# Rearranging one steady turn of a routed attention and expert kernel on TensorE, ScalarE and VectorE

## The diff under test

The lists of the steady turn are rearranged on three engines. On TensorE the places of the expert products, of the second and third pair's scores, of the values, of `turn_norm`, of `rank` and of the projections move, and the first hidden product of a turn (`first_hidden`) comes ahead of the first pair's scores. On ScalarE the second norm's guess, `token_rows`, the softmax, the score evictions, the projections' evictions and `gate_exps` move. On VectorE `first_residual` moves ahead of the sum of expert 1, and `choose` with `block_decays` ahead of the sums of experts 3 and 4. Two waits are added or moved for the new order. The two products with the identity that turn the shared rows are marked as transposes.

```diff
@@ -736,16 +736,16 @@
                 in_turn(before and head_norm(b - 1))
                 in_turn(ahead and token_norm(b + 2), chain_starts(b))
                 expert(0)
+                in_turn(before and first_residual(b - 1))
                 expert(1)
-                in_turn(before and first_residual(b - 1))
                 expert(2)
                 in_turn(before and second_norm(b - 1), ahead and gate_shift(b + 2))
+                in_turn(ahead and choose(b + 2), following and block_decays(b + 1))
                 expert(3)
                 expert(4)
-                in_turn(ahead and choose(b + 2), following and block_decays(b + 1))
+                if following:
+                    block_queries(b + 1)
                 expert(5)
-                if following:
-                    block_queries(b + 1)
                 expert(6)
                 half_state(b)
                 expert(7)
@@ -984,6 +984,8 @@
 
             def turned_norm(b):
                 act.wait_ge(*xm_mm.after(b, "xm"))
+                if not is_last(b):
+                    act.wait_ge(*hid_mm.before(b, EXPERTS[-1]))
                 a.activation(expert_tokens(b)[:], OUT[:, S:2 * S], ACT.Copy).then_inc(xm_in.sem, 1)
 
             def half_keys(b):
@@ -1034,59 +1036,59 @@
                 if before:
                     outputs(b - 1)
                 values(b, range(0, 1))
+                values(b, range(1, 2))
                 turned_places(b)
-                values(b, range(1, 2))
                 if following:
                     gathered(b + 1)
+                    shared_tokens(b + 1)
                 values(b, range(2, NP))
-                if following:
-                    projected(b + 1, 0)
                 if before:
                     head_guess(b - 1)
                 if following:
-                    shared_tokens(b + 1)
-                score_rows(b, 0)
-                expert(0)
+                    gate_exps(b + 1)
                 if ahead:
                     rstd_guess(b + 2, 0)
                 if following:
+                    projected(b + 1, 0)
+                expert(0)
+                score_rows(b, 0)
+                expert(1)
+                if following:
                     projected(b + 1, 1)
-                expert(1)
                 if before:
                     turned_out(b - 1)
-                if following:
-                    gate_exps(b + 1)
+                expert(2)
+                if following:
                     projected(b + 1, 2)
-                expert(2)
-                if following:
-                    decay_logs(b + 1)
                 if ahead:
                     turned_tokens(b + 2)
-                expert(3)
-                score_rows(b, 1)
+                if following:
+                    decay_logs(b + 1)
                 if before:
                     rstd_guess(b - 1, 1)
+                if ahead:
+                    token_rows(b + 2)
+                expert(3)
                 if following:
                     decays(b + 1)
                 if ahead:
-                    token_rows(b + 2)
+                    gate_softmax(b + 2)
                 expert(4)
-                if ahead:
-                    gate_softmax(b + 2)
+                score_rows(b, 1)
+                half_keys(b)
                 expert(5)
                 expert(6)
-                half_keys(b)
-                score_rows(b, 2)
                 expert(7)
                 if before:
                     turned_norm(b - 1)
+                score_rows(b, 2)
                 attended(b)
                 memory_rows(b)
                 if before:
                     turned_weights(b - 1)
                 if following:
+                    reaching_queries(b + 1)
                     own_blocks(b + 1)
-                    reaching_queries(b + 1)
                     near_scores(b + 1)
 
             def epilogue(b):
@@ -1182,9 +1184,11 @@
                         s = mm(bank[rows, n * P:(n + 1) * P], w, unit_tokens(p, u), start=True, stop=True)
                 s.then_inc(qkz_mm.sem, 1)
 
-            def values(b, pairs):
+            def values(b, pairs, late):
 
                 for p in pairs:
+                    if p == 1 and late:
+                        pe.wait_ge(*acc_done.after(b - 2, "x1"))
                     if p == 2:
                         pe.wait_ge(*v_in.after(b, PAIRS[0]))
                     for u in range(2):
@@ -1321,7 +1325,7 @@
                 pe.wait_ge(*av_in.after(b, "shared"))
                 for t in range(T):
                     mm(OUT[:, t * DV:(t + 1) * DV], shT[:, t * P:(t + 1) * P], ident, start=(t == 0), stop=False,
-                       skip_group_check=True)
+                       skip_group_check=True, is_transpose=True)
                 pe.wait_ge(*turn_in.after(b, "t1"))
                 pe.wait_ge(*mem_in.after(b, "om"))
                 for t in range(T):
@@ -1362,6 +1366,12 @@
                 elif e >= 3:
                     pe.wait_ge(*acc_done.after(b, EXPERTS[e - 3]))
                 mm(hid_bank(b, e)[:, 0:S], W1[:, e, :], expert_tokens(b)[:], start=True, stop=True).then_inc(hid_mm.sem, 1)
+
+            def first_hidden(b):
+
+                pe.wait_ge(*v_in.after(b, PAIRS[-1]))
+                pe.wait_ge(*turn_in.after(b, "t1"))
+                hidden(b - 2, 0)
 
             def turn_weights(b):
 
@@ -1416,54 +1426,49 @@
                     if late:
                         hidden_and_y(b - 2, e)
 
-                values(b, range(0, 1))
+                values(b, range(0, 1), late)
+                values(b, range(1, 2), late)
                 turn_places(b)
+                if following:
+                    gather(b + 1)
+                values(b, range(2, NP), late)
+                if following:
+                    project(b + 1, 0)
                 if late:
-                    pe.wait_ge(*acc_done.after(b - 2, "x1"))
-                values(b, range(1, 2))
-                if following:
-                    gather(b + 1)
-                values(b, range(2, NP))
-                if following:
-                    project(b + 1, 0)
+                    first_hidden(b)
                 pair_scores(b, 0)
-
-                pe.wait_ge(*v_in.after(b, PAIRS[-1]))
-                pe.wait_ge(*turn_in.after(b, "t1"))
-                if late:
-                    hidden(b - 2, 0)
                 if following:
                     project(b + 1, 1)
                 expert(0)
                 if before:
                     turn_out(b - 1)
+                expert(1)
                 if following:
                     project(b + 1, 2)
-                expert(1)
                 if ahead:
                     turn_tokens(b + 2)
                 if before:
                     project_out(b - 1)
                 expert(2)
-                pair_scores(b, 1)
                 if ahead:
                     token_rows(b + 2)
+                pair_scores(b, 1)
                 expert(3)
                 expert(4)
+                if before:
+                    turn_norm(b - 1)
+                cross_state(b, following)
+                pair_scores(b, 2)
                 expert(5)
-                pair_scores(b, 2)
-                cross_state(b, following)
                 expert(6)
                 cross_values(b)
-                if before:
-                    turn_norm(b - 1)
                 expert(7)
-                if ahead:
-                    rank(b + 2)
                 if before:
                     score_experts(b - 1)
                 attend(b, late)
                 turn_memories(b)
+                if ahead:
+                    rank(b + 2)
                 if before:
                     turn_weights(b - 1)
                 token_out(b)
```

More of the change, by code:

```diff
@@ L738, in iteration @@
                 expert(0)
+                in_turn(before and first_residual(b - 1))
                 expert(1)
-                in_turn(before and first_residual(b - 1))
                 expert(2)
                 in_turn(before and second_norm(b - 1), ahead and gate_shift(b + 2))
+                in_turn(ahead and choose(b + 2), following and block_decays(b + 1))
                 expert(3)
                 expert(4)
-                in_turn(ahead and choose(b + 2), following and block_decays(b + 1))
-                expert(5)
                 if following:
                     block_queries(b + 1)
+                expert(5)
                 expert(6)
@@ L1052, in iteration @@
                 if following:
+                    projected(b + 1, 0)
[3 more added lines that the diff above has]
+                if following:
                     projected(b + 1, 1)
-                expert(1)
                 if before:
                     turned_out(b - 1)
-                if following:
-                    gate_exps(b + 1)
-                    projected(b + 1, 2)
                 expert(2)
                 if following:
-                    decay_logs(b + 1)
```

(22 more changed lines are left out.)

## What the kernel has to compute

```python
x = x + attn(layernorm(x))      # per sequence: a softmax gate keeps 2 of 4 memories for each token,
                                # each memory takes the last 128 of its tokens (capacity 0.5 * 256),
                                # gated linear attention with 4 heads runs over each memory and over
                                # the whole sequence (shared), the results are summed, normed by
                                # head, multiplied with silu(x @ w_g), and projected by w_o
x = x + ffn(layernorm(x))       # scores = x @ W_gate + b_gate; the raw values of the top 2 of 8 weigh
                                # relu(x @ W1[e] + b1[e]) @ W2[e] + b2[e], all 8 experts computed
```

## The kernel as it stood

| | |
|---|---|
| median of 3 runs | 323.11 us (322.08 to 326.55) |
| profiled execution | 322.7 us, span 320.7 us |
| TensorE (PE) busy | 269.2 us, 84% |
| VectorE (DVE) busy | 242.5 us, 76% |
| ScalarE (ACT) busy | 184.1 us, 57% |
| GpSimd (POOL) busy | 49.6 us, 15% |
| chain that ended last | PE 42%, DVE 26%, ACT 13%, issue 12%, DMA 3% |
| mean granted TensorE clock | 0.979 |

### Profiler output for the unedited kernel

The page is one execution under the profiler, slowest core; times in us unless marked ns, Lnnn a source line. Parts: engine busy times, 40 slices in busy tenths (PEclk is TensorE's granted clock), DMA queues, the critical chain, the costliest instruction groups (busy, mean ns, idle before and its releaser), DMA issues.

```text
span 320.7 us, 13166 instructions
## 1 busy us (share of the span) xinstructions
PE 269.2 (84%) x5114; PEld 208.4 (65%) x5114; DVE 242.5 (76%) x962; ACT 184.1 (57%) x506; POOL 49.6 (15%) x47
## 2 busy tenths in 40 slices
PE   0566897796869978999889988998998999889895
PEld 0435465564656767768676777676876787778674
DVE  3453982998399849997899869986999499843774
ACT  2216268377447873678547954777376837534442
POOL 8121042022102210024002300221002300000000
PEclk9999597999899999999999999999999999999999
DMA  7600000000000000000000000000000000000000
GB/s 226 200 1 3 0 2 2 5 0 2 7 1 2 2 4 3 19 0 0 0 16 0 0 0 16 0 0 0 0 16 3 5 2 18 5 5 18 0 16 17
DMA packets 4757, 4.97 MB, mean 15 GB/s; under 512 B 224, under 2 KB 4448, under 8 KB 4592
## 3 DMA queue, kind: packets, MB, share of 16 engines
q1 hardware_dynamic: 4720, 4.46, 4.6%
HBM read 3.41 MB, written 1.05 MB: 14 GB/s over the span
## 4 chain that ended last, share of the span: by engine, by line
PE 42%; DVE 26%; ACT 13%; issue 12%; DMA 3%; DVEq 1%; SPq 1%; POOL 0%; ACTq 0%
PE bank L1364 5%; PE bank L1387 4%; PE bank L1329 4%; PE bank L1255 4%; PE bank L1154 4%; DVE acc L514 4%; PE bank L1225 3%; ACT scores L954 3%; PE bank L1182 3%; DMA wts<-late_dram 3%; PE bank L1241 2%; DVE ke L563 2%; DVE sg L523 2%; DVE cp L532 1%; DVE pq L574 1%
## 5 line engine op out<-in xcount | busy, mean ns | idle before, releaser
L1387 PE MATMUL bank<-wts,hid 128*128 128x128 f32 x256 | 40.7, 281 | 4.7 <-ACT hid L962 4.4
L1387 PEld LDWEIGHTS bank<-wts,hid 128*128 128x128 f32 x256 | 36.9, 191 | 12.0 <-ACT hid L962 8.7
L1364 PE MATMUL bank<-xmT,wts 128*128 128x256 f32 x112 | 36.6, 410 | 4.2 <-DVE acc L514 3.6
L962 ACT ACTIVATE hid<-bank,wts 128x256 f32<-128x256 f32 x64 | 30.1, 476 | 17.1 <-PE bank L1364 17.0
L514 DVE SCALAR_TENSOR_TENSOR acc<-bank,ew,acc 128x128 f32<-128x128 f32 x112 | 33.9, 344 | 7.0 <-PE bank L1387 5.4
L798 POOL TENSOR_TENSOR keepw<-keep,rwf 128x1024 f32<-128x1024 f32 x8 | 16.2, 2022 | 137.1 <-PE bank L1164 132.6
L954 ACT ACTIVATE scores<-bank 128x512 f32<-128x512 f32 x48 | 25.9, 594 | 11.2 <-PE bank L1255 11.2
L1255 PE MATMUL bank<-qx,kc 64*32 64x128 f32 x576 | 28.9, 283 | 1.0 <-issue 0.6
L574 DVE TENSOR_TENSOR pq<-ke,qT 128x48 f32<-128x48 f32 (+3 forms) x64 | 23.7, 380 | 0.0
L1364 PEld LDWEIGHTS bank<-xmT,wts 128*128 128x128 f32 x112 | 17.1, 190 | 9.6 <-DVE acc L514 4.9
L1241 PE MATMUL bank<-qx,km 64*16 64x32 f32 (+2 forms) x1152 | 21.1, 195 | 1.6 <-issue 1.5
(11 more groups left out here) (176 smaller groups left out, 634.2 us busy)
## 6 DMA issues: line engine op xcount, KB each, us to landing
wts<-late_dram SPq DMA_DIRECT2D x1, 1677.5 KB, 9.1
x_sb<-x_dram SPq DMA_DIRECT2D x1, 896.0 KB, 11.4
out_dram<-acc SPq DMA_DIRECT2D x7, 128.0 KB, 1.8
cst<-early_dram SPq DMA_DIRECT2D x1, 440.0 KB, 4.3
x_sb<-x_dram SPq DMA_DIRECT2D x1, 128.0 KB, 2.2
b<-b_dram SPq DMA_DIRECT2D x1, 128.0 KB, 3.8
out_dram<-acc_last SPq DMA_DIRECT2D x1, 128.0 KB, 1.8
dw<-decay_dram SPq DMA_DIRECT2D x1, 60.0 KB, 3.3
```

The lines of the kernel that those rows point to most:

```text
L962: a.activation(hid[:, e % 2, :], hid_bank(b, e)[:, 0:S], ACT.Relu, bias=b1[:, e:e + 1]).then_inc(hid_in.sem, 1)
L1364: mm(hid_bank(b, e)[:, 0:S], W1[:, e, :], expert_tokens(b)[:], start=True, stop=True).then_inc(hid_mm.sem, 1)
L1387: s = mm(y_bank(b, e)[:, t * D:(t + 1) * D], hid[:, e % 2, t * P:(t + 1) * P], W2[:, e, :], start=True, stop=True)
```

## A guess before measuring

The prediction took TensorE, with VectorE nearly in step, to bound the steady turn. Per turn 2.1 - 1.2 + 0.3 + 0.5 - 0.4 gave 1.3 us; six turns gave 7.8 us, so 323.1 became 315.3 us, range 310 to 322 us.

## On the chip

Change in run time: -4.0%.

The kernel after takes 311.23 us (310.24 to 311.51, 4 runs) against 324.83 us for the kernel before, run beside it. The ratio is 0.960, with a 95% interval of 0.9545 to 0.9659. The profiled execution took 310.24 us, with a span of 308.4 us (320.7 us before).

What follows compares the result with a forecast made beforehand.

Steps and rivals of the forecast that it cites:

- the single pass: Shared rows on TensorE, 0.68 us as four instructions: half as many should save about 0.3 us a turn.
- What bounds the turn: Steady turn of 34.38 us: TensorE leaves only 2.7 us, the most any new order can return there; both engines nearly in step.
- The wait for the guess goes: VectorE's wait for the second norm's guess, standing late on ScalarE, goes: 2.1 us a turn.
- The new wait for the first residual: VectorE will wait 1 to 1.8 us for the first residual's product, which moves later; counted as about 1.2 us.
- The late eviction of the first projection: First projection's eviction stands behind the first norm's guess and delays the next projection: a loss of about 0.4 us a turn.
- The wait for the expert weights: `rank` moves into TensorE's 0.7 us wait for the expert weights: 0.5 us a turn gained.
- The sum: For a turn, the gains less the new wait and the late eviction: 1.3 us.
- six turns run experts, which gives 7.8 us: The 1.3 us a turn counted in the six turns that run experts, taken from 323.1 us.
- The rival that had TensorE held 1.5 us in seven turns: Late first-projection eviction holds TensorE, VectorE only trades waits: about 331 us; slower by over 2% given 0.07.

## Afterwards

### Why the prediction was right, and where it was short

**The measured cause.** The kernel fell from 324.83 to 311.23 us because VectorE no longer stands still in the middle of the turn. Before, it waited 2.1 us for the second norm's guess, the input of its next step, which stood on ScalarE behind a relu and a 1.1 us score eviction. This is the steady turn from 170.11 us in the kernel before:

```profile
185.71 1.08 ACT L954 ACTIVATE scores<-bank 128x512 f32<-128x512 f32 x2 [0.85 <-PE bank L1255]
...
187.01 0.20 ACT L857 ACTIVATE rs<-lnv 128x2 f32<-128x2 f32 x1
...
187.24 0.16 DVE L394 SCALAR_TENSOR_TENSOR rs<-mv,rs 128x2 f32<-128x2 f32 x1 [2.07 <-ACT rs L857]
```

In the kernel after, the guess was there when VectorE came to it. With the guess and the token rows put behind that eviction again, and nothing else changed, the kernel took 325.52 us: all of the gain was gone. With the middle of the turn alone rearranged in the old kernel, it took 310.83 us. That part is the guess, token rows, decays and gate softmax ahead of the eviction, TensorE's token rows ahead of the second pair's scores, its third pair's scores ahead of expert 5, and VectorE's choice of memories ahead of the sums of experts 3 and 4. Of these, VectorE's order matters little in the kernel after: with the choice behind those two sums again a steady turn grew from 33.14 to 33.33 us.

**What the other moves did.** Next to the kernel with only the middle rearranged, the kernel after came to turn 1 1.9 us earlier and was 1.3 us shorter in it. It lost 0.3 us in each of turns 3 to 5 and 3.3 us in turn 7 (27.05 against 23.79 us). So the moves at the beginning and the end of the turn, with the single pass, gained and lost about the same. Of the loss in turn 7, 2.9 us are two gaps of TensorE that nothing in the profile explains.

**What bounds the turn.** The prediction said that TensorE, 31.67 us busy in a turn of 34.38 us, leaves only 2.7 us, and that the two engines run nearly in step. That held: the steady turn is now 33.14 us, with TensorE busy 30.72 us and VectorE 30.00 us. Neither can slip far. VectorE's 1.79 us behind the late guess lengthened its turn by 1.9 us, and 0.27 us more of TensorE's work lengthened it by 0.18 us. On the chain that ended last VectorE has more than TensorE in the kernel after (36% against 28%), and less in the kernel with only the middle rearranged (24% against 45%), at the same time of 311 us.

The Trainium skill ("TensorE: Matmul & The Clock Gate", the section "Architectural detail: the array is 16× 32×32, not 1× 128×128") calls the queues of ScalarE and VectorE strict first in, first out. The trace agrees: with guess and token rows early in the old kernel, the decays had left ScalarE at 192.49 us, but VectorE stood 0.89 us for the product of expert 4, until 193.66 us, and took the decays up behind that sum, at 194.25 us.

**The wait for the guess goes.** It was sized at 2.1 us a turn, and it went: VectorE's waits for the guess of a layer norm fell from 22.0 us in 14 waits to 2.7 us in 4 over the whole run. But the prediction took it as one wait with one cure. It is a chain of three. With the guess alone early, VectorE waited 2.2 us for the token rows instead, and the steady turn lost only 0.4 us. With guess and token rows early, it waited 1.30 and 0.89 us for the products of experts 3 and 4, and the steady turn stayed at 34.30 us. Only with ready work behind the norm, the choice of memories, and on TensorE the third pair's scores ahead of the expert that needs the sum of expert 3, did the turn fall, to 32.83 us. Which of these last moves is enough in the old kernel stays open. The change makes all of them, so the size came out right for a reason that the prediction did not give.

**The new wait for the first residual.** Forecast at 1 to 1.8 us and counted as 1.2 us, it measured 1.54 us in the steady turn.

**The late eviction of the first projection.** The prediction counted about 0.4 us for it. TensorE waits 1.15 us there in the steady turn, about three times that. How much of it reaches the end was not tried by itself. A bound comes from the kernel with only the middle rearranged, which has neither new wait and a steady turn 0.3 us shorter.

**The wait for the expert weights.** `rank` was to fill 0.5 us of TensorE's 0.7 us. The wait is gone from the steady turn, and over the whole run it fell from 3.4 to 1.0 us. No run tried it alone. With only the middle rearranged, 2.3 us of it were left and the time was the same, so little of it reached the end.

**The single pass.** It was put at about 0.3 us of TensorE a turn, and TensorE's busy time did fall by 0.27 us. Counting it in full in the time was too much: with plain products put back the steady turn grew by 0.18 us, and the median was 311.57 us, no difference that the intervals can show. The Trainium skill ("TensorE: Matmul & The Clock Gate", Part 4) gives about 275 ns for a 128 by 128 bf16 transpose inside a kernel. Here, in float32, each turning instruction took 273 ns, and the plain product 276 ns an instruction with two instructions for one tile.

**The sum, and the step that was short.** For a turn the forecast was 1.3 us, and turns 3 to 5 each gave 1.2 to 1.3 us. That this fits so well is partly luck, since the errors above cancelled. The step that failed is "six turns run experts, which gives 7.8 us". The six turns gave 5.4 us: 2.2 in turn 2, 1.2 to 1.3 in each of turns 3 to 5, 1.2 in turn 6, and a loss of 1.7 us in turn 7. The turns before them, counted as nothing, gave 6.8 us, and turn 1 alone 4.9 us (31.82 to 26.96 us). The waits of turn 1 in the kernel before say why:

```profile
DVE rs L394 <- ACT rs L857: 3.7, 2, 2.8
...
PE bank L1135 <- DVE xn L408: 2.0, 1, 2.0
...
PE bank L1147 <- DVE sel L476: 1.4, 1, 1.4
```

Turn 1 has no experts to fill the gaps, so the guess cost VectorE 2.8 us there, and TensorE stood 2.0 us for the first norm and 1.4 us for the choice. In the kernel after, the first of these is 1.2 us and the two of TensorE are gone from the list. Some of turn 1's gain is the clock: the granted clock was 0.95 there before and 1.00 after, with TensorE at half its full clock, 1.2 GHz, for some 3 us from about 80 us on. By that mean, at most some 1.6 us of the turn can be the clock (an estimate, 0.05 of 31.82 us). Of the 1.9 us gained before turn 1 none is, since the kernel after had the lower clock there (0.85 against 0.91 from 36.44 us to the start of turn 1). With the guess alone early turn 1 gave 1.4 us, at nearly the clock of before (0.94), and with the middle rearranged 3.6 us, at 1.00.

The prediction was right in its direction and its range (310 to 322 us), though only 1.2 us above the lower end, and right that VectorE's wait for the guess is what the change removes. It was short on what else must move for that to pay, and on the turns in which it pays. It forecast 315.3 us, 2.4% less, and 311.23 us, 4.0% less, was measured. The rival that had TensorE held 1.5 us in seven turns, ending at 331 us, got a smaller wait (1.15 us in the steady turn, 5.7 us in five waits over the run) and not its end: VectorE gave up 2.1 us and took on 1.54 us, and the time still fell.

### What to carry to other kernels

When engines run fixed lists in step, follow a stalled engine's list past the wait that you mean to remove: look up when each of its next inputs is ready, since a wait that is cured alone moves to the next step that is not. Put work whose inputs are long there behind the cured wait, and give the producing engine something else to do until the delayed results are needed. Count the gain in the filling turns of a pipeline too, where fewer steps hide the same wait. The moves on the three engines were tried together here, so it is not shown which of them could be left out.

### What the runs showed that was not expected

Turn 7 of the kernel after is 1.7 us longer than before, and TensorE stands twice within the pair scores with nothing that the profile names as the releaser. The timeline of TensorE there:

```profile
268.79 0.42 PE L1259 MATMUL bank<-qx,kc 64*32 64x128 f32 x7 [1.07 <-issue]
...
274.81 0.30 PE L1259 MATMUL bank<-qx,kc 64*32 64x128 f32 x2 [1.86 <-issue]
```

These 2.9 us fit the loss in size. The same place comes back: the kernel after with the choice put back behind the sums, with the guess put back, and with plain products again each had a gap of 1.86 to 2.05 us in turn 7, which took 26.2 to 28.5 us (the last at a granted clock of 0.94). The kernel before and the three variants of it had none of over a microsecond there, and their turn 7 took 23.8 to 25.4 us. The kernel after with the choice put back also had a gap of 1.75 us in turn 2, and that turn took 35.68 us (33.51 us in the kernel after).

The Trainium skill ("Runtime: NRT & Kernel Launch", Instruction fetch mechanics) says that an engine's instructions are fetched in blocks of 256 ahead of their use, and that a taken branch to code outside the window stalls the engine. Turn 7 is written out after the loop. No run here shows whether fetching made these gaps, and what did stays open.

TensorE's busy time in a steady turn fell by 0.93 us (31.65 to 30.72 us), of which marking the shared rows' products as transposes explains 0.27 us. The ends of matmuls are modelled, and the rest was not traced.
